# A feature-transformer network on one core: 16 KB rows, spread mix steps, shrinking last pieces and an unpacked head

## The diff under test

A slot of the ring becomes 2 MB: 8 tiles, so that each partition's row is 16 KB, read from an array in which a partition's 40 tiles lie together (a pitch of 80 KB). The ring keeps its size, with 5 slots. The last group is loaded in 13 pieces whose length falls from 16 to 1 tile of 256 columns. There are five conversion buffers instead of four. The four steps of the mix of a full group stand between conversions; in the second half of the last group they stay together. The small weights and biases come as one packed array in one load, with one more for the two side vectors; the rest of the features is multiplied as plain float32 instead of in two parts. The head no longer puts four quarters of the rows on different partitions: its matmuls have 256 or 128 columns and the biases of its second and third step are rows of ones in the operand. The general path, not run for these inputs, is one loop over four groups.

```diff
-T = 4
-SLOTS = FEATS // (P * T)
-TILES = SLOTS * T
+GROUPS = ROWS // GR
+FULL = GROUPS - 1
+HR = GR // 2
+HC = GC // 2
+TILES = FEATS // P
 REM = FEATS - TILES * P
-FULL = ROUNDS - 1
-HALVES = 2
-HR, HC, HT = GR // HALVES, GC // HALVES, T * HALVES
-HSLOTS = SLOTS // HALVES
-CUTS = (0, 2, 4, 6, 7, 8)
-PIECES = len(CUTS) - 1
-assert CUTS[-1] == HT
-
-
-def pieces(c):
-
-    cuts = CUTS if c == SLOTS - 1 else (0, HT // 2, HT)
-    return [(k, cuts[k], cuts[k + 1]) for k in range(len(cuts) - 1)]
-
-
-GROUPS = FULL + HALVES
...
+HT = 2 * T
+CUTS = (0, 16, 32, 40, 48, 56, 62, 67, 71, 74, 76, 78, 79, 80)
+PIECES = list(zip(CUTS, CUTS[1:]))
+
+
+def half_units():
+
+    out = []
+    for k, (a, b) in enumerate(PIECES):
+        n = -(-(b - a) // (2 * UT))
+        step = -(-(b - a) // n)
+        out += [(s, min(s + step, b), k) for s in range(a, b, step)]
+    return out
+
+
+HALF_UNITS = half_units()
+FIRST_HALF = sum(b <= TILES for _, b, _ in HALF_UNITS)
+
+HEAD_AT = ((5, 7, 9), (3, 5, 7))
+MIX_AFTER = ({1: (0,), 2: (1,), 3: (2,), 4: (3,)}, {1: (0, 1, 2, 3)})
+CLIP_AFTER = ((6, 8, 9), (4, 6, 8))
+CHECKS = FULL * SLOTS + len(PIECES)
...
+                sp.wait_ge(converted, UNITS * (r - 1) + SLOT_UNITS * (c + 1))
+                sp.wait_ge(checked, SLOTS * (r - 1) + c + 1)
 
             for c in range(SLOTS):
-                sp.dma_start(w_sb[:, T * c:T * c + T], w_main[c]).then_inc(w_landed[c], 16)
-                sp.dma_start(x_full[:, c], x_main[0, c]).then_inc(x_landed[c], 16)
-            with sp.Fori(1, FULL) as r:
+                sp.dma_start(w_sb[:, T * c:T * c + T], w_main[:, T * c:T * c + T]).then_inc(w_landed[c], 16)
+                sp.dma_start(x_full[:, c], x_main[0, :, T * c:T * c + T]).then_inc(x_landed[c], 16)
+            for r in range(1, FULL):
                 for c in range(SLOTS):
                     slot_free(r, c)
-                    sp.dma_start(x_full[:, c], x_main[r, c]).then_inc(x_landed[c], 16)
-            load_last_round(FULL, STREAMING)
-            sp.wait_ge(y_ready, GROUPS)
+                    sp.dma_start(x_full[:, c], x_main[r, :, T * c:T * c + T]).then_inc(x_landed[c], 16)
+            held = -1
+            for k, (a, b) in enumerate(PIECES):
+                if (b - 1) // HT > held:
+                    held = (b - 1) // HT
+                    slot_free(FULL, held)
+                sp.dma_start(x_ring[:, HC * a:HC * b],
+                             x_last[:, HC * a:HC * b]).then_inc(piece_landed[k], 16)
...
-            act.dma_start(ut[0:1, 0], us).then_inc(ut_landed, 16)
-            act.dma_start(ut[0:1, 1], them).then_inc(ut_landed, 16)
-            act.wait_ge(filled, 4)
+            act.dma_start(ut[0:1, :, :], sides).then_inc(sides_landed, 16)
+            act.dma_start(small_sb[:, :], small).then_inc(small_landed, 16)
+            act.wait_ge(ones_set, 1)
             act.dma_start(xr_sb[0:REM, :], x_rem).then_inc(rem_landed, 16)
-            for k in range(0, PARTS * PART, PART):
-                act.dma_start(wr_sb[k:k + REM, :], w_rem).then_inc(rem_landed, 16)
-                act.dma_start(wr_sb[k + REM:k + REM + 1, :], b_ft).then_inc(rem_landed, 16)
-
-            act.wait_ge(rem_landed, REM_LOADS)
-            for k in range(PART, PARTS * PART, PART):
-                nc.scalar.copy(xr_sb[k:k + REM, :], xr_sb[0:REM, :]).then_inc(rem_copied, 1)
-            act.dma_start(w1_sb[:], W1).then_inc(head_landed, 16)
-            for q in range(Q):
-                act.dma_start(w2_sb[L2 * q:L2 * q + L2, L3 * q:L3 * q + L3], W2).then_inc(head_landed, 16)
-                act.dma_start(wo_sb[L3 * q:L3 * q + L3, q:q + 1], Wo).then_inc(head_landed, 16)
-            for dst, src in ((b1_sb, b1), (b2_sb, b2), (bo_sb, bo)):
-                act.dma_start(dst[:], src.to_broadcast(dst.shape)).then_inc(head_landed, 16)
...
+            def add_rem(bank, col, n, stop=False):
+
+                return nc.tensor.matmul(bank, w_rem, xr_sb[:, bass.ds(col, n)], start=False, stop=stop)
 
             def head_step(i, s, n):
 
-                m = n // Q
-                sums = head_psum(i, n)
-                bias = (b1_sb, b2_sb, bo_sb)[i][:, :, :].rearrange("a q m -> a (q m)")
-                nc.tensor.matmul(sums, bias, ones_row[:, 0:m], start=True, stop=False)
                 if i == 0:
+                    sums = bc[0:L2, 0, 0:n]
+                    nc.tensor.matmul(sums, b1, ones_row[:, 0:n], start=True, stop=False)
                     pe.wait_ge(l0_ready, s + 1)
-                    for q in range(Q):
-                        for side in range(2):
-                            mm = nc.tensor.matmul(sums[L2 * q:L2 * q + L2], w1_sb[:, side],
-                                                  l0[:, side, m * q:m * q + m], start=False, stop=side == 1)
-                    mm.then_inc(h1_done, 1)
+                    nc.tensor.matmul(sums, w1[0], l0[:, 0, 0:n], start=False, stop=False)
+                    nc.tensor.matmul(sums, w1[1], l0[:, 1, 0:n], start=False, stop=True).then_inc(h1_done, 1)
                 if i == 1:
                     pe.wait_ge(l1_ready, s + 1)
-                    nc.tensor.matmul(sums, w2_sb[:, :], l1[:, 0:m], start=False, stop=True).then_inc(h2_done, 1)
+                    nc.tensor.matmul(bc[0:L3, 1, 0:n], w2, l1[:, 0:n], start=True, stop=True).then_inc(h2_done, 1)
                 if i == 2:
                     pe.wait_ge(l2_ready, s + 1)
-                    nc.tensor.matmul(sums, wo_sb[:, :], l2[:, 0:m], start=False, stop=True).then_inc(hy_done, 1)
-
-            def full_group(r, before, first=False):
-
-
+                    nc.tensor.matmul(bc[0:1, 2, 0:n], wo, l2[:, 0:n], start=True, stop=True).then_inc(hy_done, 1)
...
+            for j, (a, b, _) in enumerate(HALF_UNITS):
+                h = a // TILES
+                i = j - h * FIRST_HALF
+                multiply(half_bank(h), UNITS * FULL + j, j % BUFFERS, a - h * TILES, b - a, HC,
+                         a % TILES == 0, b % TILES == 0)
+                if i == 1:
+                    add_rem(half_bank(h), FULL * GC + h * HC, HC)
+                if i in HEAD_AT[h]:
+                    head_step(HEAD_AT[h].index(i), FULL - 1 + h, (GR, HR)[h])
...
+            def mix(i, s, bank, row, n):
+
+                halves = n // HR
+
+                def rows(ap):
+                    return ap.rearrange("p (h s r) -> p h s r", h=halves, s=2)
+
+                def side(k):
+                    one = ut[:, k, bass.ds(row, n)].rearrange("p (h s r) -> p h s r", h=halves, s=1)
+                    return one.to_broadcast([P, halves, 2, HR])
+
+                us, them = rows(by_us[:, 0:2 * n]), rows(by_them[:, 0:2 * n])
+                if i == 0:
+                    nc.vector.tensor_tensor(us, rows(bank), side(0), ALU.mult).then_inc(mix_step, 1)
+                if i == 1:
+                    nc.vector.tensor_tensor(them, rows(bank), side(1), ALU.mult).then_inc(mix_step, 1)
+                if i == 2:
+                    dve.wait_ge(mix_step, 3 * s + 2)
+                    nc.vector.tensor_tensor(rows(mixed[:, 0:2 * n]), us, them[:, :, ::-1], ALU.add).then_inc(mix_step, 1)
+                if i == 3:
+                    dve.wait_ge(mix_step, 3 * s + 3)
+                    to = l0[:, :, 0:n].rearrange("p s (h r) -> p h s r", h=halves)
+                    nc.vector.tensor_scalar(to, rows(mixed[:, 0:2 * n]), 0.0, 1.0, ALU.max,
+                                            ALU.min).then_inc(l0_ready, 1)
...
+                    if u == 2:
                         dve.wait_ge(unit_used, UNITS * r)
-                        mix(r - 1, ft[:, r - 1], (r - 1) * GR, GR)
-                    if c == 3:
+                    if 2 <= u < 6:
+                        mix(u - 2, r - 1, ft[:, r - 1], (r - 1) * GR, GR)
+                    if u == 9:
                         clip_l1(r - 1, GR)
-                    if c == 4:
+                    if u == 13:
                         clip_l2(r - 1, GR)
-                    if c == 5:
-                        copy_y(r - 1, (r - 1) * (GR // Q), GR)
-
-            before = (FULL - 1, ft[:, FULL - 1], (FULL - 1) * GR, GR)
-            used = UNITS * FULL
-            for h in range(HALVES):
-                s, bank, row, n = before
-                for i in range(HSLOTS):
-                    c = h * HSLOTS + i
-                    for k, a, b in pieces(c):
-                        u = T // UT * c + k
-                        dve.wait_ge(piece_landed[c][k], 16)
-                        convert(UNITS * FULL + u, u % BUFFERS, x_ring[:, c, HC * a:HC * b], True)
-                    if i == 0:
-                        dve.wait_ge(unit_used, used)
-                        mix(s, bank, row, n)
-                    if i == 2:
-                        clip_l1(s, n)
-                    if i == 3:
-                        clip_l2(s, n)
-                    if i == 4:
-                        copy_y(s, row // Q, n)
```

(215 more changed lines are left out.)

281 lines of the change are left out of this document (69 added, 212 removed).

## What the kernel has to compute

```python
ROWS, INPUTS, L1, L2, L3 = 1024, 5128, 128, 32, 32
w = w_in @ W_ft + b_ft        # w_in, b_in: 1024 x 5128 float32 of zeros and ones
b = b_in @ W_ft + b_ft        # W_ft: 5128 x 128 float32
l0 = us * concatenate([w, b], axis=1) + them * concatenate([b, w], axis=1)
l0 = clip(l0, 0.0, 1.0)
l1 = clip(l0 @ W1 + b1, 0.0, 1.0)     # W1: 256 x 32
l2 = clip(l1 @ W2 + b2, 0.0, 1.0)     # W2: 32 x 32
return l2 @ Wo + bo                   # Wo: 32 x 1
```

## Baseline

| | before |
|---|---|
| time, median of 3 runs | 126.62 us (126.5 to 126.95) |
| span of the profiled execution | 124.8 us |
| TensorE matmul busy | 102.0 us (82%) |
| VectorE busy | 80.2 us (64%) |
| ScalarE busy | 86.7 us (70%) |
| bytes moved, mean rate | 44.81 MB, 359 GB/s |
| chain that ended last | DMA 55%, TensorE 18%, issue 6%, VectorE 6% |

### Its profile

One profiled execution on the slowest core, in us unless ns is written; L12 is line 12 of the kernel. 1 busy time (PEld: TensorE's weight loads), 2 busy tenths in 40 slices (PEclk: granted clock), 3 DMA queues, 4 the chain that ended last, 5 costly groups with the idle time before them and its releaser, 6 DMA issues.

```text
span 124.8 us, 1791 instructions
## 1 busy us (share of the span) xinstructions
PE 102.0 (82%) x545; PEld 75.7 (61%) x545; DVE 80.2 (64%) x157; ACT 86.7 (70%) x96; POOL 2.3 (2%) x8
## 2 busy tenths in 40 slices
PE   0069999975998969999888699999859999999540
PEld 0054477744665637766645377686648989899420
DVE  0484959799995695664456965644895577655520
ACT  0404149999989896888788878886887778888000
POOL 7000000000000000000000000000000000000000
PEclk9999756999599999999999999999999999999965
DMA  4999999999999999999999999999999999970000
GB/s 126 376 337 420 414 392 366 420 428 412 410 423 420 423 428 418 420 420 420 420 420 420 418 423 420 420 420 410 414 406 407 411 408 411 399 251 3 0 4 5
DMA packets 9696, 44.81 MB, mean 359 GB/s; under 512 B 1592, under 2 KB 1870, under 8 KB 5840
## 3 DMA queue, kind: packets, MB, share of 16 engines
q1 hardware_dynamic: 9080, 44.57, 88.7%
q10 hardware_dynamic: 608, 0.13, 0.6%
HBM read 44.70 MB, written 0.00 MB: 358 GB/s over the span
## 4 chain that ended last, share of the span: by engine, by line
DMA 55%; PE 18%; issue 6%; DVE 6%; ACTq 5%; ACT 4%; POOL 2%; SPq 0%; DVEq 0%; POOLq 0%
DMA x_ring<-x_main 32%; DMA x_ring<-x_last 18%; PE ft L287 7%; PE ft L288 6%; DMA wr_sb<-b_ft 6%; ACT low_copy L253 2%; DVE x_unit L434 2%; PE bc L309 2%; ACT ut L243 2%; ACTq L239 1%; POOL xr_sb L216 1%; ACTq L236 1%; ACTq L237 1%; DVE mixed L452 1%; DVE bc L448 1%
## 5 line engine op out<-in xcount | busy, mean ns | idle before, releaser
L287 PE MATMUL ft<-x_unit,w_high 128*128 128x512 f32 (+1 forms) x200 | 73.4, 382 | 16.6 <-DVE x_unit L434 16.5
L253 ACT ACTIVATE low_copy<-x_ring 128x2048 bf16<-128x2048 uint16 x39 | 74.4, 1914 | 14.1 <-DMA x_ring<-x_main 8.8
L288 PE MATMUL ft<-x_unit,w_low 128*128 128x512 f32 (+1 forms) x200 | 69.6, 364 | 0.0
L434 DVE CAST x_unit<-x_ring 128x1024 fp32r<-128x1024 f32 (+2 forms) x83 | 52.4, 669 | 22.1 <-DMA x_ring<-x_main 18.4
L287 PEld LDWEIGHTS ft<-x_unit,w_high 128*128 128x128 f32 x200 | 39.8, 199 | 30.1 <-issue 11.1
L288 PEld LDWEIGHTS ft<-x_unit,w_low 128*128 128x128 f32 x200 | 40.0, 200 | 4.8
L253 ACT ACTIVATION_READ_ACCUMULATOR low_copy<-x_ring (+1 forms) x39 | 7.5, 193 | 0.0
L417 DVE TENSOR_TENSOR w_low<-w_sb,w_cut 128x512 fp32r<-128x512 f32 x10 | 6.8, 684 | 0.0
L413 DVE TENSOR_SCALAR w_cut<-w_sb 128x512 uint32<-128x512 uint32 x10 | 4.2, 419 | 2.3 <-DMA w_sb<-w_main 2.3
L233 ACT COPY xr_sb<-xr_sb 8x2048 f32<-8x2048 f32 x1 | 1.9, 1898 | 5.4 <-DMA wr_sb<-b_ft 5.4
L243 ACT COPY ut<-bc 128x512 f32<-128x512 f32 x4 | 2.1, 600 | 4.2 <-issue 4.2
(11 more groups left out here) (35 smaller groups left out, 27.2 us busy)
## 6 DMA issues: line engine op xcount, KB each, us to landing
x_ring<-x_main SPq DMA_DIRECT2D x30, 1024.0 KB, 21.5
x_ring<-x_last SPq DMA_DIRECT2D x18, 512.0 KB, 17.5
w_sb<-w_main SPq DMA_DIRECT2D x10, 256.0 KB, 14.7
x_ring<-x_last SPq DMA_DIRECT2D x3, 256.0 KB, 13.9
x_ring<-x_last SPq DMA_DIRECT2D x2, 128.0 KB, 12.4
xr_sb<-x_rem ACTq DMA_DIRECT2D x1, 64.0 KB
w_sb<-W ACTq DMA_DIRECT2D x4, 4.0 KB
wo_sb<-Wo ACTq DMA_DIRECT2D x4, 0.1 KB
```

The source lines that it names most:

```text
L253: nc.scalar.activation(low_copy[:, c % 2], lower(x_ring[:, c]), ACT.Copy, accum_out=low_sums[:, bass.ds(r * SLOTS + c, 1)]).then_inc(slot_ ...
L287: nc.tensor.matmul(bank, w_high[:, w0 + t], x[:, t], start=start and t == 0, stop=False)
L288: mm = nc.tensor.matmul(bank, w_low[:, w0 + t], x[:, t], start=False, stop=stop and t == tiles - 1)
L434: nc.vector.tensor_copy(x_unit[:, buf, 0:x.shape[-1]], x).then_inc(converted, 1)
```

## Measured

The edit hardly moved the run time (+0.3%).

The kernel after the change takes 127.01 us (median of 20 runs, 126.57 to 127.24) against 126.63 us before (20 runs): a ratio of 1.003, 95% interval 1.0016 to 1.0043. It is slower by 0.3%, where 126.0 us, 0.5% faster, was forecast. The spans of the profiled executions are 125.5 us after and 124.8 before. They differ by 0.7 us, more than the medians (0.38 us), since the profiled execution after was the slowest of its 20 (127.24 us).

A forecast was written before the change was run, and what follows sets the result against it. Transfers bound the kernel while inputs stream; from the last quarter VectorE and TensorE trail them. Terms of -2.0 us and +1.6 us gave 126.2 us, leaned to 126.0 us, range 124.0 to 128.0.

The forecast's parts named there:

- a lean of -0.2: Whole kernel: from 126.2 us, a slight lean to better overlap from spread mix steps and five buffers, to 126.0 us.
- Faster transfers: Input stream: longer rows and one packed small load land the third group about 2.0 us earlier.
- the rate: Input stream: 16 KB rows raise about 420 GB/s to an estimated 426, 1.1 us less over 80 us.
- the weight rows and the small loads at the start: Start of the stream: 4 KB weight rows give some 0.3 us, one packed small load should return 0.6 us.
- A longer lag in the last quarter: Behind the third group's landing: TensorE's lag and the final head together grow, +1.6 us in all.
- +1.9 us in the first half group: Last group's first half: it ends 18.6 us after the third group's landing instead of 16.7, 1.9 us lost.
- -0.5 us in the second: Last group's second half: cheaper late head steps return 0.5 us.
- +0.2 us behind: Behind the last group: the final head costs 0.2 us more.
- Pieces that arrive late: Last group's first half: 2 MB blocks leave 3.8 us of matmuls undone after a landing; the second comes 10 us behind.
- The unpacked head: Head in the first half group: float32 matmuls cost about 0.43 us each at 256 columns, 2.1 us in all.
- Spread mix steps: Mix of the groups: steps spread between conversions, with five buffers, overlap better; part of the lean from 126.2 to 126.0 us.
- The strongest way to slower: Stream: longer rows at 80 KB pitch bring no rate, coarse blocks still cost 1.6 us, giving 128.2 us; slower 0.24.

## Looking back

### Why the prediction was wrong

The main cause of the outcome: TensorE is the limit of the last quarter, and the change gave it a later start and more work there. The mix behind its last matmul began 2.45 us later (119.04 against 116.59 us) although the data of the third group landed 1.56 us earlier; a shorter ending, 2.05 us from the store to the end instead of 4.08, paid nearly all of it back. That leaves 127.01 us instead of 126.63, a ratio of 1.003 (1.0016 to 1.0043). The forecast was 126.0 us, by -2.0 us for the transfers, +1.6 us for a longer lag and head, and a lean of -0.2. By the profiled executions the transfers gave 0.4 us less than that and lag and head took 2.7 us more, while an ending that no term named gave 2.0 us: that the time missed the forecast by only 1.0 us is luck.

- **Faster transfers: right in kind, 1.56 us instead of 2.0.** Before, slots of 1 MB with 8 KB rows landed every 2.49 us (57.49 to 67.43 us, four slots); after, slots of 2 MB with 16 KB rows every 4.89 us (61.28 to 85.75 us, five slots). That is 422 against 429 GB/s, 1.6% more. Of the last 12 MB up to that landing the change gained 0.45 us (from 56.38 against 57.49 us to 85.75 against 87.31), which is 1.1 us over 30 MB, as forecast for the rate. So some 0.4 us are left, an estimate, for the weight rows and the small loads at the start, where 0.9 us were put down. Longer rows and larger transfers came together; which of them raised the rate wasn't tried apart.
- **A longer lag in the last quarter: the step that failed is the sum "+1.6 in all", which measured 4.01 us for the lag and 0.28 us for the final head.** The forecast split it into +1.9 us in the first half group, -0.5 us in the second and +0.2 us behind. By the starts of matmuls, the border between the two half groups lay 16.8 us behind the landing of the third group before (104.07 - 87.31) and 19.8 us after (105.52 - 85.75), +3.0 us. The second half took 12.5 us before and 13.5 us after, +1.0 us. Of the 3.0 us, 2.8 are the later start (5.5 us behind the landing instead of 2.7: twice the work is left in a 2 MB slot, and then comes the gap), 0.8 the head, 0.3 the rest of the features and 0.5 breaks between units; a wait of 1.45 us is gone.
- **In the first half the path was right and the work on it mis-sized.** The forecast let TensorE reach the second 2 MB block 10.7 us behind the landing, and it came to it at 10.4 (96.19 - 85.75). From there it gave 7.9 us: 24 tiles with two matmuls each at 0.12 us, 5.8 us, and 2.1 us of head. It took 9.3 us: 6.7 for the tiles and 2.6 for the head. Matmuls of 256 columns followed each other in 0.12 us only within an unbroken run; the first of each run took 0.22 us, as did the step from the last one to a head step (0.21). Behind each head step the second unit (four tiles, eight matmuls) also began 0.24 us after the last matmul of the first one: VectorE converts only after its clip, and the clip waits for the head step (clip at 102.80, conversion from 103.14, next unit at 103.86).
- **In the second half nothing came back, and 1.0 us was added:** 0.6 us where the rest of the features is added (0.92 instead of 0.31 us to the next matmul, with 0.22 us of waiting for VectorE, which does the four mix steps first) and 0.35 us in breaks between units. The forecast had -0.5 us here, for later head steps at 128 columns.
- **Pieces that arrive late were named in the forecast and were real.** With the first two 2 MB pieces of the last group cut into four of 1 MB and nothing else changed, the kernel took 125.49 us instead of 127.01; TensorE then began the last group at 90.11 us instead of 91.29 and the last mix came 1.52 us earlier. The length of the first pieces, 16 tiles for 8, cost 1.5 us.
- **The unpacked head was mis-sized.** The forecast had 2.1 us for the three steps at 256 columns, and "cheaper late head steps return 0.5 us" at 128. Measured: 1.52 + 0.55 + 0.52 = 2.59 us in the first half, against 0.75 + 0.61 + 0.41 = 1.77 before; and 0.88 + 0.33 + 0.31 = 1.52 us in the second, against 0.61 + 0.58 + 0.29 = 1.48. Behind the last group it took 4.09 us, against 4.06, where both ran at a granted clock of 1.00. Nothing came back: what the dropped bias matmuls save, the wider columns take. A float32 matmul of 256 columns (two records in the timeline) took 0.46 to 0.55 us where a float32r one took 0.12. With the packed head put back and nothing else changed, the kernel took 125.53 us, 1.5 us less; with the head's matmuls on a quarter of their columns, so that three quarters of the rows got no output, it took 123.91 us, which bounds what those columns cost.
- **One term was missing.** The rest of the features went from one float32r matmul to a float32 one, in the first half of the last group from 0.30 to 0.63 us; the diff showed it and no term priced it. It wasn't tried alone.
- **Spread mix steps: right in kind.** Before, TensorE waited 1.45 us for VectorE behind the first mix of the last group; after, no such wait stands there. Spread steps, the fifth buffer and the later start came together and weren't tried apart, so what each of them did is not shown.
- **The ending was taken as unchanged, and was worth 2.03 us.** Both kernels jump over a general path that isn't run, and the change wrote it as one loop. With that code left out of the kernel before, it took 124.15 us instead of 126.81, the end 1.74 us behind the store instead of 4.08. With the code on TensorE and VectorE made long again in the kernel after, it took 129.15 us, 2.1 us more, in the trace all behind the store (3.78 us instead of 2.05). A store of one row from one partition instead of four changed nothing (126.72 us). The Trainium skill, page "Runtime: NRT & Kernel Launch", section "Instruction fetch mechanics", says that a taken branch to a target outside the window of loaded code forces a load before the engine can go on. The traces agree as far as they go: each of the three profiled kernels with long code loads a 16 KB packet of instructions within 0.8 us behind the end of its span, and none of the five with short code or without it does; those end 1.74 to 2.05 us behind the store instead of 3.78 to 4.52. That the engine stood still for such a load is not shown. The same section gives this as a reason to unroll; here it is the unrolled code, jumped over, that costs.
- The strongest way to slower that the forecast named, longer rows that bring no rate, isn't what happened: they brought some, and the time ended above the forecast by the size of the lag. The two costs tried apart, 1.5 us each, are together larger than what the transfers gained; that both can be had back together wasn't tried.

### What to carry to other kernels

Where a stream ends, ask which engine trails it, and price every change by that engine's own work from there on: here the transfers ended sooner and the kernel didn't. A spacing read inside a run of matmuls (0.12 us here) is too low for the whole stretch (6.7 us where it gave 5.8); count the breaks too. Larger transfers with longer rows gave 1.6% of rate in the middle of this stream and cost 1.5 us as the first pieces that an engine waited for. Look at the time behind the last store too: here a fallback path that never runs cost 1.7 to 2.3 us when it was long, because the kernel jumps over it at the end.

### What the runs showed of the hardware that was not expected

- Code that isn't run costs time at the end. Store to end: 4.08 us with the long general path, 1.74 us without it; and 2.05 us with it as one loop, 3.78 us with that loop partly written out on TensorE and VectorE.
- 2 MB slots with 16 KB rows at a pitch of 80 KB streamed at 429 GB/s over five slots, 1 MB slots with 8 KB rows at 422 GB/s over four.
- The granted clock near the end differs from one execution to the next: 0.50 from 122.00 us to the store in the profiled execution after, 1.00 from 122.30 in the run with long code. The head behind the last group took 4.41 us in the one and 4.09 in the other.
- Several matmuls of 32 output rows, put on four quarters of the partitions, overlap: sixteen records of 64 columns took 0.38 us by starts (before), where four records of 256 columns on one quarter, as many columns in all, took 0.98 us.
